# Second layer's attention: the second batch's keys computed during the first FFN, its query in the tail of the down products

**Trace summary.** How to read it: one execution, slowest core, us unless ns; L and a number is a source line. 1 busy time by engine, 2 the same in 40 slices (tenths; PEclk the granted TensorE clock), 3 DMA queues, 4 the chain that set the end, 5 groups by cost and what they waited for, 6 DMA issues and landing times.

```text
span 603.6 us, 10735 instructions
## 1 busy us (share of the span) xinstructions
PE 487.9 (81%) x4003; PEld 329.3 (55%) x4003; DVE 386.1 (64%) x1196; ACT 251.3 (42%) x552; POOL 133.6 (22%) x147
## 2 busy tenths in 40 slices
PE   5658369999999888656657799999999985798984
PEld 2435246766666565434534567667667563465662
DVE  4357547988886753869956356556555546688972
ACT  3323126854865534336413335445445343122220
POOL 2212011365375434100022202202202000112120
PEclk8787569999999969859877799999999998989997
DMA  4877847546625630400036365474264100000000
GB/s 111 186 170 282 208 92 155 138 105 137 145 60 118 146 87 14 110 1 1 0 91 135 73 144 123 99 158 111 66 126 109 33 2 1 0 8 17 8 16 16
DMA packets 42343, 54.37 MB, mean 90 GB/s; under 512 B 19068, under 2 KB 35260, under 8 KB 40718
## 3 DMA queue, kind: packets, MB, share of 16 engines
q1 hardware_dynamic: 42018, 53.15, 38.1%
q10 hardware_dynamic: 272, 0.52, 0.3%
HBM read 40.53 MB, written 12.95 MB: 89 GB/s over the span
## 4 chain that ended last, share of the span: by engine, by line
PE 34%; issue 20%; DVE 16%; ACT 3%; POOL 1%; DMA 0%; POOLq 0%; SPq 0%; ACTq 0%; DVEq 0%
PE psum L1381 5%; PE psum L1626 4%; PE psum L1448 3%; PE psum L1435 3%; PE psum L1643 3%; PE psum L1417 3%; DVE arena L1010 2%; PE psum L1364 2%; PE psum L1481 2%; PE psum L1398 2%; PE psum L1314 1%; DVE arena L984 1%; DVE arena L1006 1%; PE psum L1634 1%; PE psum L1431 1%
## 5 line engine op out<-in xcount | busy, mean ns | idle before, releaser
L739 ACT ACTIVATE arena<-psum 125x448 f32<-125x448 f32 x192 | 94.0, 543 | 51.3 <-PE psum L1435 50.2
L1417 PE MATMUL psum<-arena 99*112 99x375 bf16 (+1 forms) x256 | 88.0, 359 | 32.1 <-issue 21.4
L1010 DVE CUSTOM_DVE_ANT_0 arena<-psum,maskqk 112x375 bf16<-112x375 f32 x128 | 68.4, 546 | 45.0 <-issue 43.7
L1006 DVE TENSOR_REDUCE arena<-psum 112x1 f32<-112x375 f32 x128 | 66.1, 543 | 34.2 <-PE psum L1417 31.7
L524 POOL TENSOR_TENSOR arena<-arena 128x750 f32<-128x750 f32 (+1 forms) x32 | 33.9, 1060 | 239.9 <-ACT arena L707 239.9
L1435 PEld LDWEIGHTS psum<-arena 102*125 102x125 bf16 x768 | 67.9, 142 | 14.0 <-ACT arena L739 3.7
L1435 PE MATMUL psum<-arena 102*125 102x112 bf16 x768 | 71.9, 226 | 1.9 <-ACT arena L739 1.9
L1417 PEld LDWEIGHTS psum<-arena 99*112 99x112 bf16 (+1 forms) x256 | 34.0, 136 | 60.4 <-issue 36.6
L1448 PE MATMUL psum<-arena 125*32 125x112 f32 x1536 | 58.8, 273 | 0.0
L1381 PE MATMUL psum<-arena,w_k 128*128 128x375 f32 x128 | 54.4, 553 | 1.4 <-DVE arena L973 1.4
L1398 PE MATMUL psum<-w_v,arena 128*125 128x256 f32 x192 | 53.4, 404 | 1.2 <-ACT arena L698 1.2
(11 more groups left out here) (193 smaller groups left out, 744.3 us busy)
## 6 DMA issues: line engine op xcount, KB each, us to landing
k_scr<-arena SPq DMA_DIRECT2D x48, 187.5 KB, 2.7
arena<-k_scr SPq DMA_DIRECT2D x16, 562.5 KB, 6.3
arena<-k_scr SPq DMA_DIRECT2D x16, 375.0 KB, 7.8
arena<-in_ctx_n SPq DMA_DIRECT2D x8, 375.0 KB
arena<-k_scr SPq DMA_DIRECT2D x16, 187.5 KB, 8.7
arena<-in_ctx_T SPq DMA_DIRECT2D x8, 375.0 KB, 4.0
q_scr<-arena SPq DMA_DIRECT2D x48, 56.0 KB, 2.8
arena<-q_scr SPq DMA_DIRECT2D x16, 168.0 KB, 3.1
```

The lines of the kernel that those rows point to most:

```text
L739: act.activation(pr[k % NP], t_bank[k % 2][0:KP, 0:GROUP * SQ], ACT.Exp).then_inc(s["p_ready"], 1)
L1006: dve.tensor_reduce(nmax[:, k:k + 1], s_bank[at_bank][0:SQ, 0:SK], AX.X, ALU.max, negate=True).then_inc(s["nmax_ready"], 1)
L1010: dve.tensor_tensor_reduce(masked[at_bank], s_bank[at_bank][0:SQ, 0:SK], maskqk[:, :], 1.0, -2 * INF, ALU.add, ALU.max, accum_out=nmax[:, ...
L1417: pe.matmul(s_bank[at % NS][0:SQ, 0:SK], qx[i][0:rows, k, :], kx[i][0:rows, k, :], start=True, stop=True).then_inc(s["s_mm"], 1)
```

**Timings so far.**

| what | value |
| --- | --- |
| time of the kernel, median of 3 (lowest to highest) | 600.57 us (600.47 to 604.8) |
| the profiled execution's own time | 605.35 us |
| span of the profiled execution | 603.6 us |
| PE busy | 487.9 us (81%) |
| DVE busy | 386.1 us (64%) |
| ACT busy | 251.3 us (42%) |
| POOL busy | 133.6 us (22%) |
| chain that ended last: PE, issue, DVE | 34%, 20%, 16% |

**Reference program.**

```python
x = x + jnp.tanh(g_xattn[0]) * _L0_xattn_ref(_layernorm(x, axis=-1), ctx_1024, mask_BxS2_ik0, ...)
x = x + jnp.tanh(g_ffn[0]) * _L0_ffn_ref(_layernorm(x, axis=-1), ...)      # int8 fake quantisation, SiLU gate
x = x + jnp.tanh(g_xattn[1]) * _L1_xattn_ref(_layernorm(x, axis=-1), ctx_1024, mask_BxS2_bk0, mask_SxS2_bk1, ...)
x = x + jnp.tanh(g_ffn[1]) * _L1_ffn_ref(_layernorm(x, axis=-1), ...)      # fp4 fake quantisation

def _mha(x1, x2, x2_mask, attn_mask, Wq, Wk, Wv, Wo, bo):                  # second layer's attention
    q = (x1 @ Wq).reshape(b, s1, HEAD_NUM, HEAD_DIM)
    k = (x2 @ Wk).reshape(b, s2, HEAD_NUM, HEAD_DIM)
    v = (x2 @ Wv).reshape(b, s2, HEAD_NUM, HEAD_DIM)
    dots = jnp.einsum('bqhd,bkhd->bhqk', q, k) / np.sqrt(HEAD_DIM)
    dots = dots * (~x2_mask)[:, None, None, :]
    dots = jnp.where(attn_mask[None, None, :, :], -jnp.inf, dots)
    return jnp.einsum('bhqk,bkhd->bqhd', softmax(dots), v).reshape(b, s1, N_DIM) @ Wo + bo
```

**Modification.** The second batch's keys of the second layer (two halves, K) are issued on PE ahead of the first FFN, into banks 4 and 5 and not into the shared preparation bank; DVE moves them out while the first FFN prepares its operands, ACT rounds their high and middle parts (kh, km) after the third and seventh SiLU, POOL makes the rests, and SP stores them. They are placed as soon as `y_done` allows, ahead of the constant rows of buffers 1 and 2. The tokens of the first two batches are normalised together, in the tail of the down products, and the second batch's query follows the first's: QX 1 and Q 1 after the last down product. The first batch's query moves by one batch of down products (QX from after the fifth to after the sixth, Q from the sixth to the seventh). The second layer's attention starts with the first batch's scores, and these wait for `y_done`.

```diff
         if kind in ("T", "PV", "E", "D", "G", "OUT", "S", "A", "K", "V", "kh", "km", "qh", "qm", "N", "M", "C", "R", "X", "QX", "Q") and not 0 <= n < NB:
+            continue
+        if l == 1 and n == 1 and kind in ("kh", "km", "K", "qh", "qm"):
             continue
...
                     store_queries(s, turn + 1)
-                    store_keys(s, turn + 1)
+                    if l == 0 or turn:
+                        store_keys(s, turn + 1)
                     place_queries(s, turn + 1)
...
                         place_fill(s, turn + 1)
-                    place_keys(s, turn + 1)
+                    if l == 0 or turn:
+                        place_keys(s, turn + 1)
                 elif l == 0:
...
             place_keys(s, 0)
+            store_keys(s, 1)
             store_queries(s, 0)
...
             sp.wait_ge(g0["y_done"], NB)
+            place_keys(s, 1)
             constant_rows(1, 1)
...
                 if l:
+                    split(s, 1, q32, qparts, qr, "qh_ready", "qr_ready", "qm_ready", "ql_ready", "q_stored")
                     pool.wait_ge(g0["y_done"], NB)
...
                 for turn in range(NB):
-                    if turn + 1 < NB:
+                    if turn + 1 < NB and (l == 0 or turn):
                         prepare(turn + 1)
...
                     pool.wait_ge(s["k_stored"], NB * 48)
-                    split(attn[1], 0, k32, kparts, kr, "kh_ready", "kr_ready", "km_ready", "kl_ready", "k_stored")
+                    for n in range(2):
+                        split(attn[1], n, k32, kparts, kr, "kh_ready", "kr_ready", "km_ready", "kl_ready", "k_stored")
                     pool.wait_ge(s["q_stored"], NB * 48)
...
                                scale=s_w0[0][:, n // 2:n // 2 + 1]).then_inc(g0["sil_ready"], 1)
+                if n == 2:
+                    prep_step(1, "kh", 0, 1)
+                elif n == 6:
+                    prep_step(1, "km", 0, 1)
...
-            token_deviations(NORM["first_1"], 0, 1)
+            token_deviations(NORM["first_1"], 0, 2)
             act.wait_ge(attn[0]["q_stored"], NB * 48)
-            for name in ("QX", "Q", "qh", "qm"):
-                prep_step(1, name, 0, 0)
-            token_deviations(NORM["rest_1"], 1, NB)
+            for name, n in (("QX", 0), ("Q", 0), ("qh", 0), ("QX", 1), ("qm", 0), ("Q", 1)):
+                prep_step(1, name, 0, n)
+            token_deviations(NORM["rest_1"], 2, NB)
+            for name in ("qh", "qm"):
+                prep_step(1, name, 0, 1)
...
                 dve.wait_ge(s["ctx_loaded"][i], (n // NBUF + 1) * (32 if l else 16))
-                dve.scalar_tensor_tensor(k32[:, k, :], prep[BANK_OF["K"][k]][:, 0:SK], b_k[l][:, k:k + 1], keepb[i],
+                bank = banks[4 + k] if l and n == 1 else prep[BANK_OF["K"][k]]
+                dve.scalar_tensor_tensor(k32[:, k, :], bank[:, 0:SK], b_k[l][:, k:k + 1], keepb[i],
                                          ALU.add, ALU.mult).then_inc(s["k32_ready"], 1)
...
                     keys(0, 0, 1)
-                else:
-                    normalise(1, 0)
-                    keys(1, 0, 1)
                 for turn in range(NB + 1):
...
             dve.tensor_copy(gm[0:1, 13:14], gm[0:1, 2:3]).then_inc(g0["diag_ready"], 1)
+            for k in range(HALF):
+                keys(1, k, 1)
             dve.wait_ge(g0["zT_mm"], 2)
...
                 dve.wait_ge(g0["y_done"], b + 1)
-                if b == 0:
-                    token_moments(0, 1)
-                elif b == 1:
-                    token_norms(NORM["first_1"], 0, 1)
-                    dve.tensor_scalar(xn, x[:, 0, :], x_mv[:, 0, 0:1], ln_r[:, 0:1], ALU.subtract, ALU.mult
+                if b == 1:
+                    token_moments(0, 2)
+                elif b == 2:
+                    token_norms(NORM["first_1"], 0, 2)
+                if b in (2, 5):
+                    n = int(b == 5)
+                    if n:
+                        dve.wait_ge(attn[1]["xT_mm"], 1)
+                    dve.tensor_scalar(xn, x[:, n, :], x_mv[:, n, 0:1], ln_r[:, n:n + 1], ALU.subtract, ALU.mult
                                       ).then_inc(attn[1]["xn_ready"], 1)
-            token_moments(1, NB)
-            token_norms(NORM["rest_1"], 1, NB)
+            token_moments(2, NB)
+            token_norms(NORM["rest_1"], 2, NB)
...
                 ctxT = craw[i][:, 0:HALF * SK].rearrange("p (f n) -> p f n", f=HALF) if l else ctxT0
-                bank = prep[BANK_OF.get(kind, (0,) * 4)[k]]
+                bank = banks[4 + k] if kind == "K" and l and n == 1 else prep[BANK_OF.get(kind, (0,) * 4)[k]]
                 if kind == "X":
...
                 elif kind == "K":
-                    if k == 1:
+                    if l and n == 1:
+                        if k == 0:
+                            pe.wait_ge(s["ctx_loaded"][i], 32)
+                            pe.wait_ge(s["oT_ready"], NB)
+                            pe.wait_ge(attn[0]["pv_out"], NB)
+                    elif k == 1:
                         pe.wait_ge(s["k32_ready"], n * HALF + 1)
...
                         pe.wait_ge(const_rows[l], 32 if l else 64)
+                        if l:
+                            pe.wait_ge(g0["y_done"], NB)
                     elif k == 0:
...
+            for k in range(HALF):
+                prep_step(1, "K", k, 1)
             global_max(0, SQ)
...
                     pe.wait_ge(g0["h_ready"], n - 2)
+                elif n == 2:
+                    pe.wait_ge(attn[1]["k32_ready"], 2 * HALF)
                 for w, name, off in ((0, "gate_mm", 0), (1, "up_mm", 1)):
...
                 last.then_inc(g0["down_mm"], 1)
-                if b == 4:
+                if b == 5:
                     prep_step(1, "QX", 0, 0)
-                elif b == 5:
+                elif b == 6:
                     prep_step(1, "Q", 0, 0)
+                elif b == 7:
+                    prep_step(1, "QX", 0, 1)
+                    prep_step(1, "Q", 0, 1)
...
-    for n, names in enumerate((FIRST, SECOND) if l == 0 else ("", "QX Q K0")):
+    for n, names in enumerate((FIRST, SECOND) if l == 0 else ()):
         for name in names.split():
```

**Effect.** Faster: a run takes 1.4% less time than it did.

The changed kernel took 594.55 us (median of 4 runs, 592.05 to 596.91) beside 602.56 us (median of 4, 600.47 to 604.8) for the kernel before: a ratio of 0.9855 with a 95% interval of 0.981 to 0.9899, a gain of 6 to 11 us.

The account below looks back on a forecast made before the run. The prediction took a string of waits at the seam, no full engine, as the bound. Second scores at 327 instead of 335.01 gain 8 us, less 1 us in the FFN: 7 us, so 593.5 us, range 589 to 598.

Parts of the forecast that it names:

- No engine is full at the seam: Between first FFN and second attention: waits set the path; bringing the second batch's scores forward from 335.01 should reach the end.
- The first scores start near 310: Second attention's start, before at 313.54: first query about 1.2 us later, 1.25 us issue, about 2.5 us to land.
- The first batch's turn loses the 4.20 us wait and about 3 us of key work: First batch's turn, 21.5 us long before: without both, the engines would allow the second scores at 325.
- The transfers hold the second scores to about 327: Queue waits for constant rows behind placed keys, then second query needs about 10 us: 325 to 329, gain 8 us.
- The first FFN loses 1 us to the key work: VectorE, busy 13.49 of the FFN's 16.00 us, gets two key evictions just ahead of it: 1 us lost.
- The early query as part of the gain: Seam: second batch's query made early, sharing normalisation with the first batch; no size of its own was given.

**Why the prediction was right, and where its terms were off.**

The main cause of the gain is the keys' trip through memory, which stood in the seam between the first FFN and the second attention and no longer does. Second-layer keys of a batch are split into three parts, stored, and placed again as 1,125 KB; the placing alone took 8.7 us from its last issue to the scores in the kernel before, with the DMA engines 98% busy, and TensorE stood 4.20 us for it; now the second batch's scores start 0.29 us behind the product in front of them. With the second batch's keys alone made, stored and placed early the kernel took 593.48 us against 606.57 us (ratio 0.9794, interval 0.9716 to 0.9873), as good as the whole change (0.9855, 0.981 to 0.9899). With the keys computed early but stored and placed where they were before, the second batch's turn ended 59.1 us after the first eviction of a down product (VectorE's first move of one out of its bank, the event from which both kernels are measured here); before it was 61.9, with the whole change 51.4 us: the trip is 7.7 of the 10.5 us, by one profile of each.

- *No engine is full at the seam; the path is a string of waits, and what brings the second batch's scores forward reaches the end.* Right: the second batch's scores came 7.9 us sooner after the first eviction, and from the end of that batch's turn to the end of the program both kernels take the same time to 0.3 us (248.2 and 248.4).
- *The first scores start near 310*, which is 16.5 us after the first eviction: right, 16.74 were measured, but two things cancelled in it. The first query was to be placed 1.2 us later; it was 0.1 us later than in the profile before (11.45 against 11.37 us from the first eviction), because that profile had run the end of the down products at a lower clock. Against an execution of the same instructions at full clock (10.20 us) the query came 1.25 us later, as forecast. And it needed 4.0 us from the end of its issue to the scores, and not 2.5: its last 56 KB took 4.3 us to land with the placing of the second batch's keys issued right behind (3.8 in the kernel with the keys alone early), and 2.7 to 3.5 us in the four profiles where that placing came later.
- *The first batch's turn loses the 4.20 us wait and about 3 us of key work*: the second half was too large. From the first scores to the transpose of their maxima the turn went from 12.8 to 12.0 us, 0.8 us. The value products that take the place of the keys there ran at the lower clock at first (four in 1.91 us, before in 1.03).
- *The transfers hold the second scores to about 327*, 33.5 us after the first eviction: right, 33.63 us. The queue of transfers did stand longer for the constant rows behind the placed keys (from 310.78 to 320.60, 9.8 us, before 4.6), and the query's way from there was shorter than the 10 us taken, 8.3. The key product in front of those scores ended at about the same time (0.29 us before), so engines and transfers now meet there.
- *The first FFN loses 1 us to the key work*: it lost nothing. From the last batch's residual of the first layer to the first eviction of a down product it took 38.26 us before and 38.21 with the key products, the two evictions and the two roundings in it. VectorE's busy 13.49 of 16 us was read as no room, but the key products ran on an idle TensorE, the evictions while VectorE would have waited for the transposes, and the roundings in ScalarE's gaps.
- *Not foreseen: the clock.* Behind the 4.20 us wait TensorE did the start of the next turn at a granted clock of 0.62, in 7.51 us; in the changed kernel at 0.98, in 4.86 us; and with the wait of the old kernel filled in part by idle products (2.50 us of it were left), at 1.00, in 4.68 us. This added 2.65 us to the gain. The Trainium skill, on the page "TensorE: Matmul & The Clock Gate", section "HAM oscillation — how this bites in real kernels", describes such a burst of products that starts slow because a DMA wait stood in front of it; the trace agrees, with 7.51 against 4.86 us for the same products.
- *The early query as part of the gain*: the prediction did not part it from the keys. Alone it gave a ratio of 0.9964 (0.9928 to 1.0001), at most 4 us, and the changed kernel without it lost nothing.

The time forecast was 593.5 us (589 to 598), and 594.55 were measured. The sum was a gain of 7 us. At the end of the second batch's turn the trace shows 10.5: 7.9 to the second scores (8 were forecast), 2.65 of clock, and nothing lost in the FFN (1 was forecast). Of the 7.9, 0.8 us come from the slow end of the down products in the profile before, so the change itself brought about 7 us to the second scores and 9.7 in all. The medians differ by 8.0 us, with an interval of 6 to 11, since executions of either kernel differ by several us ahead of the seam. The mechanism was right; that the total came within 1 us was in part luck, as the clock added what the sum had not, and the total moves by several us from one execution to the next.

**What to carry to other kernels.**

Ahead of a seam, look for work that doesn't depend on the stage being finished and ends in a long transfer: it is the trip that has to start early, not only the computing, and one run with the trip alone put back tells the two apart. A wait of TensorE can have two prices, its own length and slow products behind it (here 4.20 and 2.65 us); read the granted clock of the stretch after the wait. Where executions differ by several us ahead of the place of the change, measure from an event just in front of it and not by one total, and compare the granted clock up to the first mark too: here it alone moved that mark by 1.24 us.

**What the runs showed of the hardware.**

One fall of TensorE's clock in a busy turn cost about 3 us. In the kernel before with ten idle products put into its 4.20 us wait, TensorE stood 1.10 us ahead of the scores in the last turn (0.34 us in the kernel before), and about 2.5 us after that stand it went from the upper of its two levels (2.4 GHz) to the lower (1.2 GHz), for some 6 us. Its timeline there, from the stand through the slow products to the first fast ones:

```profile
473.35 0.66 PE L1417 MATMUL psum<-arena 96*112 96x375 bf16 x3 [1.10 <-issue]
...
475.63 0.39 PE L1435 MATMUL psum<-arena 102*125 102x112 bf16 x4
...
476.66 0.62 PE L1435 MATMUL psum<-arena 102*125 102x112 bf16 x4
...
482.87 0.39 PE L1435 MATMUL psum<-arena 102*125 102x112 bf16 x4
```

Four transposed scores (L1435) went from 0.39 to 0.62 us, and the turn from 18.25 us in the kernel before to 21.91 us, at a granted clock of 0.84 against 1.00. Of these 3.66 us, 0.76 are the longer stand and the rest the clock: more than the 2.83 us that the filled wait had brought in the second batch's turn. Whether the stand brought the fall is not shown. With the second batch's keys alone moved early, TensorE stood 0.90 us at the same place, and the clock stayed at 1.00 through that turn (18.80 us):

```profile
460.24 0.66 PE L1439 MATMUL psum<-arena 96*112 96x375 bf16 x3 [0.90 <-issue]
```

Why TensorE stood longer there was not tried. Nor is it known why the kernel before ran from 600.52 to 609.95 us in 13 runs. Such falls may be a part of it, but not the whole: the changed kernel's profile was 1.8 us later than that of the kernel before at the end of the first layer's attention, at a granted clock of 0.89 up to there against 0.87.

A transfer can land later for one that is issued behind it. The last 56 KB of the first query landed 4.3 and 3.8 us after their issue in the two profiles where the 1,125 KB of the second batch's keys were issued right behind them, and after 2.7 to 3.5 us in the four where these came later.
